# Four modes to a matmul in a spectral layer's mode mixing, a masked eviction behind them, and turning copies that walk runs of four channels

## The chip, the cores and the metric

The kernel runs on all 8 cores of one Trainium2 chip, one sample of the batch on each. The metric is the device time of the slowest core in microseconds. A core has five engines with instruction streams of their own (TensorE for matmuls, VectorE, ScalarE, GpSimd, and SyncE, which issues the transfers) and 16 DMA engines; they meet through semaphores only.

## The reference, cut to what matters

Two spectral layers follow each other on an image of 256 x 256 points with 64 channels; each adds to its input:

```python
x = x + _L0_conv_ref(_gn(x), W_res, b_res, fw0, fw1)   # silu(spectral + X @ W_res + b_res)
x = x + _L1_conv_ref(_gn(x), conv, skip_kernel, skip_bias)   # spectral + x @ skip + bias
# spectral part of layer 0 (modes = 16)
top = einsum('bixy,ioxy->boxy', X_ft[:, :, :16, :16], w0)      # low rows
bot = einsum('bixy,ioxy->boxy', X_ft[:, :, 240:, :16], w1)     # high rows
# spectral part of layer 1
out = einsum('bxyi,xyio->bxyo', x_ft[:, :16, :16, :], w)
```

The Fourier transforms are matmuls with tables of cosines and sines. The two `einsum`s are the *mode mixing*: for each of the 16 x 16 modes (kx, ky) the 64 input channels are multiplied by a 64 x 64 complex matrix of that mode's own. No weight is used twice in a core, so the weights of layer 0 (16 MB of float32) and of layer 1 (8 MB) stream through once.

## The kernel before, in words

There are five stages, each a block with one instruction stream for each engine and a meeting of all engines at its end.

*First pass.* The image comes in by slices of 32 columns; VectorE takes group statistics, TensorE transforms along the height (`dft_h`), ScalarE copies the product out. At half and at the end TensorE transposes the result in eight steps (`turn`), and ScalarE copies each step's PSUM bank into `Yt` (L466; the pattern is made by `turned`). Then come the transform along the width (`dft_w`) and `combine`, which leaves the 256 modes in `Xall`.

*Mixing, layer 0* (`mixing(0, ...)`). VectorE scales the modes by the normalisation and writes them into the tile `modes`, one half of it together with GpSimd (`scale_sign`, lines L657 and L659; GpSimd's half counts up `signs`). The mixing itself goes by eight parts b0 to b7 of 32 modes each. The weights of a part (2 MB in layer 0, 1 MB in layer 1) sit in one of 5 slots (6 in layer 1); in layer 0 the first four are loaded during the first pass, the fifth at the stage's start, the others when a part has been multiplied and its slot is free (SyncE waits on `prod`). In a part TensorE does a matmul for each mode and each sign of the sum, line L828, with 64 columns of weights moving over 4 stationary columns (2 in layer 1) of that mode. Four such matmuls in a row write to the four 32-row groups of a PSUM bank `Op`. ScalarE evicts the even parts (L765), VectorE the odd ones (L633), into `Ob`; ScalarE then takes the sum of squares of every part (L758). Behind b5 and behind b7 TensorE gathers the rows by small matmuls with a table `join` (L791, in layer 0 also L797), ScalarE and VectorE copy them to `Qf`, and the norm goes through a chain of small operations into the scales of the next stage.

*Layer 0 pass.* Chunk by chunk the inverse transform and the skip product (L986, whose first instruction is the first matmul of this stage), the activation, the residual, and the forward transform for the next layer, again with `turn` and `turned` copies at half and at the end (L1084).

*Mixing, layer 1*, as above with one sign, so 32 matmuls a part, and six of the eight parts loaded ahead. *Layer 1 pass*, the inverse transform and the output.

Each engine's order is that of the code. A matmul of float32 stands in the trace as two records, each with a weight load of its own. All transfers go through SyncE's one queue, in the order of issue.

## Time and profile before

| | us |
|---|---|
| median of the two runs shown | 428.48 |
| the two runs | 414.5 and 442.47 |
| the profiled execution | 410.3 |
| span of its slowest core (core 5) | 408.4 |
| spans of the eight cores | 397.4 to 408.4 |

Busy shares of the span on core 5: TensorE 78%, VectorE 63%, ScalarE 53%, GpSimd 22%. All times below are those of core 5 from the start of its span. By the timeline the first pass lasts to 77.6 us, the mixing of layer 0 to 139, the layer 0 pass to 273, the mixing of layer 1 to 300, the layer 1 pass to the end.

A share of busy time is an average over stages with different limits. In the timeline each row has its start, its length and in brackets how long the engine had been idle before it and what ended the idle time; "issue" stands where the engine waited for nothing that the profile shows as a semaphore. The granted clock is the share of full speed that TensorE was given: 1.00 is 2.4 GHz, 0.50 is 1.2 GHz.

### The profile page before, as it was taken

How to read it: one execution, taken by the hardware profiler on the slowest of the kernel's cores; microseconds unless marked ns; L12 is line 12 of the kernel's file. 1: busy time of each engine (PE TensorE's matmuls, PEld its weight loads, DVE VectorE, ACT ScalarE, POOL GpSimd, SP SyncE). 2: the span in 40 equal slices, each digit the busy share in tenths (PEclk: the TensorE clock that was granted, in tenths of full speed). 3: DMA queues.
4: the chain of work that ended last, by engine and by line, in shares of the span. 5: the costliest groups of instructions: out<-in, count | busy, mean ns of one | idle time of the engine just before them, and what ended most of it. 6: DMA issues, size and time to landing. Idle time of an engine off the chain costs nothing. (4 is left out here: it accounts for less than half of the span.)

```text
span 408.4 us, 9165 instructions; the slowest of 8 cores (397.4 to 408.4 us)
## 1 busy us (share of the span) xinstructions
PE 318.7 (78%) x3636; PEld 231.2 (57%) x3636; DVE 256.9 (63%) x821; ACT 216.7 (53%) x362; POOL 88.7 (22%) x82
## 2 busy tenths in 40 slices
PE   0678748555574698998899999674839999999996
PEld 0224214354454497986778775353627777777773
DVE  0099499460000571476894998853179899987775
ACT  1115315511121844786847556533466899977774
POOL 0000000020000116785877789100020000000000
PEclk9989999956587657999999999668685999999999
DMA  7998999999769313595967854706000284444448
GB/s 209 317 338 245 317 333 352 342 335 342 267 199 306 144 57 103 173 303 178 307 223 260 283 180 138 279 8 221 3 2 0 95 318 207 190 171 195 195 197 293
DMA packets 15103, 88.06 MB, mean 216 GB/s; under 512 B 1780, under 2 KB 2388, under 8 KB 7892
## 3 DMA queue, kind: packets, MB, share of 16 engines
q1 hardware_dynamic: 15060, 87.47, 62.8%
q8 instruction: 29, 0.48, 0.5%
q14 instruction: 14, 0.11, 0.1%
HBM read 68.59 MB, written 18.87 MB: 214 GB/s over the span
## 5 line engine op out<-in xcount | busy, mean ns | idle before, releaser
L1093 POOL TENSOR_TENSOR tiles<-tiles,act_out 128x512 f32<-128x512 f32 x64 | 80.4, 1273 | 31.8 <-ACT act_out L1059 31.2
L986 PE MATMUL Rp<-Wskip,xts 128*128 128x128 f32 x512 | 73.0, 288 | 4.9 <-PEq L587 1.8
L986 PEld LDWEIGHTS Rp<-Wskip,xts 128*128 128x128 f32 x512 | 69.3, 201 | 11.3 <-ACT act_out L1059 6.2
L220 DVE BATCH_NORM_STATS2 bst<-tiles 128x6 f32<-128x64 f32 (+1 forms) x352 | 57.4, 241 | 8.9 <-POOL tiles L1093 8.9
L220 DVE BATCH_NORM_STATS2 rows<-tiles 128x6 f32<-128x256 f32 x128 | 42.2, 412 | 25.9 <-DMA tiles<-in_x 25.9
L1059 ACT ACTIVATE act_out<-Rp,itau 128x512 f32<-128x512 f32 x64 | 43.5, 683 | 20.4 <-PE Rp L998 18.9
L1263 DVE SCALAR_TENSOR_TENSOR Tl<-Tp,q,Th 128x512 f16<-128x512 f32 x64 | 47.4, 743 | 10.1 <-ACT Th L1233 10.1
L173 PE MATMUL Yp<-tiles,tab 128*64 128x512 f32 x128 | 33.3, 671 | 24.6 <-DMA Rt<-in_tab_r 13.3
L573 DVE TENSOR_TENSOR S<-Sp,Sh 99x512 f16<-99x512 f32 (+1 forms) x56 | 38.2, 683 | 22.6 <-ACT Sh L566 22.2
L1233 ACT ACTIVATE Th<-Tp,q 128x512 f16<-128x512 f32 x64 | 43.7, 684 | 13.6 <-PE Tp L1196 12.9
L566 ACT ACTIVATE Sh<-Sp,tab 99x512 f16<-99x512 f32 (+1 forms) x56 | 38.1, 685 | 11.0 <-PE Sp L558 9.0
L633 DVE COPY Ob_m<-Op_m 128x512 f32<-128x512 f32 x8 | 5.5, 691 | 55.5 <-PE Op_m L828 55.4
L1196 PE MATMUL Tp<-tab,tiles 128*128 128x128 f32 x256 | 40.2, 283 | 0.1
L173 PEld LDWEIGHTS Yp<-tiles,tab 128*64 128x64 f32 x128 | 9.5, 154 | 46.8 <-issue 16.8
L460 ACT ACTIVATE xts<-Yp 128x512 f32<-128x512 f32 x16 | 9.6, 598 | 46.8 <-PE Yp L173 46.8
L1196 PEld LDWEIGHTS Tp<-tab,tiles 128*128 128x128 f32 x256 | 31.4, 146 | 3.7 <-DVE Tl L1263 0.5
L558 PE MATMUL Sp<-D,rows 96*99 96x64 f16 (+3 forms) x320 | 26.7, 224 | 6.5 <-DVE rows L539 6.5
L558 PEld LDWEIGHTS Sp<-D,rows 96*99 96x99 f16 (+1 forms) x320 | 25.3, 140 | 9.9 <-DVE rows L539 7.3
L530 POOL COPY rows<-rows 32x528 f16<-32x528 f16 (+1 forms) x6 | 5.3, 903 | 101.3 <-ACT rows L521 101.3
L998 PE MATMUL Rp<-S,G 99*128 99x512 f16 x64 | 24.9, 394 | 1.5 <-DVE S L573 1.5
L1212 PE MATMUL Rp<-G,S 93*128 93x256 f16 x128 | 24.7, 274 | 0.0
L1208 PE MATMUL Rp<-Th,Whi 128*128 128x512 f16 x64 | 24.5, 383 | 0.1
(179 smaller groups left out, 439.7 us busy)
## 6 DMA issues: line engine op xcount, KB each, us to landing
tiles<-in_x SPq DMA_DIRECT2D x11, 2048.0 KB, 17.2
xts<-in_xt SPq DMA_DIRECT2D x32, 512.0 KB, 5.2
out<-xts SPq DMA_DIRECT2D x10, 1024.0 KB, 4.1
tiles<-in_fw SPq DMA_DIRECT2D x4, 2048.0 KB, 17.0
more_weights_ahead<-in_fw SPq DMA_DIRECT2D x3, 2048.0 KB, 33.1
S<-in_conv SPq DMA_DIRECT2D x6, 1024.0 KB, 7.1
out<-rows SPq DMA_DIRECT2D x4, 1024.0 KB, 4.0
xts<-in_fw SPq DMA_DIRECT2D x1, 2048.0 KB, 15.5
```

What stands on the lines that cost most here:

```text
L173: last = nc.tensor.matmul(bank[rows * t:rows * t + rows, :], Fh[:, hb, 0:rows], tile[:, hb].rearrange("p (w c) -> p w c", c=C)[:, wide * j ...
L220: return nc.vector.bn_stats(bst[:, st, g, :], tiles.rearrange("p t b (w c) -> p (t b w) c", c=C)[:, :, 2 * g:2 * g + 2])
L558: last = nc.tensor.matmul(bank[0:K3, width * u:width * u + width], Q16[:, o0 + u].rearrange("p a k -> p (a k)"), D16[:, P * half + w0:P * ...
L566: return nc.scalar.activation(Sh[0:K3, n % 2, :].rearrange("p (w o) -> p w o", o=o), bank[0:K3, :].rearrange("p (o w) -> p w o", o=o), ACT ...
L573: return nc.vector.tensor_tensor(S16[0:K3, half, w0:w0 + width, o0:o0 + o], bank[0:K3, :].rearrange("p (o w) -> p w o", o=o), Sh[0:K3, n % ...
L986: last = nc.tensor.matmul(Rp[ch % BR][:, P * i:P * i + P], xts[:, u % XT, P * wp:P * wp + P], Wskip[:, :], start=i == 0, stop=False)
L998: nc.tensor.matmul(Rp[t % BR][:, :], G16[0:K3, P * hb:P * hb + P], S16[0:K3, t // HC, w0:w0 + 8, :].rearrange("p w c -> p (w c)"), start=F ...
L1059: nc.scalar.activation(act_out[:, ch % AO, :], Rp[ch % BR][:, :], ACT.Silu, scale=itau[:, 0:1])\
L1093: nc.gpsimd.tensor_tensor(chunk(ch), chunk(ch), act_out[:, ch % AO, :], ALU.add).then_inc(x1_ready, 1)
L1196: last = nc.tensor.transpose(Tp[t % BT][:, P * i:P * i + P], tiles[:, SLOT1[st], hb, P * wp:P * wp + P], ident)
L1233: nc.scalar.activation(Th[:, t % NT, :], Tp[t % BT][:, :], ACT.Copy, scale=q[:, 0:1]).then_inc(th_ready, 1)
L1263: nc.vector.scalar_tensor_tensor(out=Tl[:, t % NT, :], in0=Tp[t % BT][:, :], scalar=q[:, 0:1], in1=Th[:, t % NT, :], op0=ALU.mult, op1=ALU ...
```

## The change

*Mixing.* One matmul now takes four modes: their 16 stationary columns (8 in layer 1) and their four 64-column weight blocks, 256 columns. Of its 16 x 256 products only the blocks where a mode meets its own weights are wanted. The eviction multiplies by a mask (8 more columns in the table `tab`) that is 1 on those blocks and 0 elsewhere; VectorE does it for all eight parts, and ScalarE keeps the squares. The `join` table has a quarter of its former size, since one stationary serves all four column blocks; the number of join matmuls stays. `modes` in layer 0 has a layout with the four columns of a mode side by side for each sign, which takes three operations for each quarter and half instead of two, and one more subtraction for the mean.

*Turning copies.* `turned` walks the same elements in another order: its innermost run is four neighbouring channels (contiguous in the destination, apart in PSUM) instead of the modes (contiguous in PSUM, apart in the destination). Number and size of the copies stay.

```diff
-    join = [np.zeros((3, 4, 32, 4, 2, 2, M)), np.zeros((1, 4, 32, 4, 2, 2, M))]
+    join = [np.zeros((3, 4, 32, 2, 2, M)), np.zeros((1, 4, 32, 2, 2, M))]
     for layer, kind, ky, s, g in np.ndindex(2, 3, M, 2, 2):
         if (layer and (kind or g)) or (kind and g != kind - 1):
             continue
-        join[layer][kind, ky % 4, s * (2 - layer) + g, ky // 4, 0, s, ky] = 1
-        join[layer][kind, ky % 4, s * (2 - layer) + g, ky // 4, 1, 1 - s, ky] = (1 if s == 0 else -1) * (1 - 2 * g)
+        row = ky % 4 * (4 - 2 * layer) + s * (2 - layer) + g
+        join[layer][kind, ky // 4, row, 0, s, ky] = 1
+        join[layer][kind, ky // 4, row, 1, 1 - s, ky] = (1 if s == 0 else -1) * (1 - 2 * g)
...
+    for layer in range(2):
+        mode = np.arange(P) % 32 // (4 - 2 * layer)
+        mask[mode < 4, 10 + 4 * layer + mode[mode < 4]] = 1
...
-            rows = Yt[half % len(Yt)].rearrange("p j t s c -> p (j t s) c").rearrange("p k (u c) -> p c u k", u=parts)
-            return (rows[:, 4 * g:4 * g + 4],
-                    bank[:, :].rearrange("p (c u k) -> p c u k", c=4, u=parts)[:, :, :, 0:2 * kx])
+            rows = Yt[half % len(Yt)].rearrange("p j t s c -> p (j t s) c").rearrange("p k (u c) -> p u k c", u=parts)
+            return (rows[:, :, :, 4 * g:4 * g + 4],
+                    bank[:, :].rearrange("p (c u k) -> p u k c", c=4, u=parts)[:, :, 0:2 * kx])
...
-                MODES = M * M * (6, 2)[layer]
+                MODES = M * M * (8, 2)[layer]
                 modes = rows_room[:, 0:2 * MODES].bitcast(F32)
-                modes = modes.rearrange("p (m f s) -> p m f s", f=3, s=2) if layer == 0 else modes.rearrange("p (m s) -> p m s", s=2)
+                modes = modes.rearrange("p (k m f s) -> p k m f s", k=2, f=2, s=2) if layer == 0 else modes.rearrange("p (m s) -> p m s", s=2)
...
-                def bring_out(eng, copy, first, done):
-                    for b in range(first, PARTS, 2):
-                        eng.wait_ge(prod, b + 1)
-                        copy(Ob[:, :, 2 * b:2 * b + 2, :],
-                             Op[b % 4][:, :].rearrange("p (i a o) -> p a i o", i=2, a=4)).then_inc(done, 1)
-                        yield b
+                def bring_out(v):
+
+                    own = mask[:, 10 + 4 * layer:14 + 4 * layer].unsqueeze(2).unsqueeze(3).to_broadcast([P, 4, 2, C])
+                    for b in range(PARTS):
+                        v.wait_ge(prod, b + 1)
+                        nc.vector.tensor_tensor(Ob[:, :, 2 * b:2 * b + 2, :],
+                                                Op[b % 4][:, :].rearrange("p (i a o) -> p a i o", i=2, a=4),
+                                                own, ALU.mult).then_inc(out_v, 1)
...
-                    ops.tensor_tensor(modes[:, ms, 1:3, sg], by_mode[:, ms],
-                                      rs[:, 2 * sg:2 * sg + 1].unsqueeze(1).to_broadcast([P, 4 * M, 2]), ALU.mult)
-                    return ops.tensor_tensor(modes[:, ms, 0, sg], by_mode[:, ms, 1],
-                                             rs[:, 2 * sg + 1:2 * sg + 2].to_broadcast([P, 4 * M]), ALU.mult)
+                    plus, minus = rs[:, 2 * sg:2 * sg + 1], rs[:, 2 * sg + 1:2 * sg + 2]
+                    ops.tensor_tensor(modes[:, 0, ms, :, sg], by_mode[:, ms],
+                                      plus.unsqueeze(1).to_broadcast([P, 4 * M, 2]), ALU.mult)
+                    ops.tensor_tensor(modes[:, 1, ms, 1, sg], by_mode[:, ms, 0], plus.to_broadcast([P, 4 * M]), ALU.mult)
+                    return ops.tensor_tensor(modes[:, 1, ms, 0, sg], by_mode[:, ms, 1], minus.to_broadcast([P, 4 * M]), ALU.mult)
...
-                            zeros = [modes[0:C, 0, 1, 0:1]] if layer == 0 else [modes[C * s:C * s + C, 0, s:s + 1] for s in range(2)]
+                            zeros = [modes[0:C, 0, 0, 0, 0:1], modes[0:C, 1, 0, 1, 0:1]] if layer == 0 else [modes[C * s:C * s + C, 0, s:s + 1] for s in range(2)]
...
-                    for _ in bring_out(v, nc.vector.tensor_copy, 1, out_v):
-                        pass
+                    bring_out(v)
...
-                        act.wait_ge(out_a if b % 2 == 0 else out_v, b // 2 + 1)
+                        act.wait_ge(out_v, b + 1)
...
-                    for b in bring_out(act, lambda o, i: nc.scalar.activation(o, i, ACT.Copy), 0, out_a):
+                    for b in range(PARTS):
                         square(b)
-                        square(b + 1)
...
-                        for out_by in (out_a, out_v):
-                            pe.wait_ge(out_by, (k + 8) // 4)
+                        pe.wait_ge(out_v, (k + 8) // 2)
                         for a in some:
                             for k4 in (k, k + 4):
-                                last = nc.tensor.matmul(JOIN[k4][:, 0:4 * C], join[:, 0, a],
+                                last = nc.tensor.matmul(JOIN[k4][:, 0:4 * C], join[:, 0],
                                                         Ob[:, a, k4:k4 + 4, :].rearrange("p k c -> p (k c)"),
...
-                            pe.wait_ge(out_a if b % 2 == 0 else out_v, (b - 4) // 2 + 1)
+                            pe.wait_ge(out_v, b - 4 + 1)
                         for i in range(2):
-                            for ky4 in range(4):
-                                cols = slice(256 * i + C * ky4, 256 * i + C * ky4 + C)
-                                for s in range(SG):
-                                    for t in range(4):
-                                        ky = 4 * ky4 + t
-                                        mode = M * (2 * b + i) + ky
-                                        if layer == 0:
-                                            xv = modes[:, mode, 1 - s:3 - s].rearrange("p s g -> p (s g)")
-                                            w = slots[b % WS].rearrange("p (m s o) -> p m s o", o=C, s=2)[:, M * i + ky, s]
-                                        else:
-                                            xv = modes[:, mode]
-                                            w = slots[b % WS].rearrange("p (m o) -> p m o", o=C)[:, M * i + ky]
-                                        last = nc.tensor.matmul(Op[b % 4][32 * t:32 * t + MR, cols], xv, w,
-                                                                start=s == 0, stop=s == SG - 1)
+                            for s in range(SG):
+                                for t in range(4):
+                                    own = slice(M * (2 * b + i) + 4 * t, M * (2 * b + i) + 4 * t + 4)
+                                    here = slice(M * i + 4 * t, M * i + 4 * t + 4)
+                                    if layer == 0:
+                                        xv = modes[:, s, own].rearrange("p m f s -> p (m f s)")
+                                        w = slots[b % WS].rearrange("p (m s o) -> p m s o", o=C, s=2)[:, here, s]
+                                    else:
+                                        xv = modes[:, own].rearrange("p m s -> p (m s)")
+                                        w = slots[b % WS].rearrange("p (m o) -> p m o", o=C)[:, here]
+                                    last = nc.tensor.matmul(Op[b % 4][32 * t:32 * t + 4 * MR, 4 * C * i:4 * C * i + 4 * C], xv, w,
+                                                            start=s == 0, stop=s == SG - 1)
```

How the order of instructions changes is seen at three places. TensorE in the mixing of layer 0 (`Op_m` are the part's banks; the name behind the arrow is the slot of the weights; `4x64` is rows by columns of the output; `x128` counts instructions, two parts), before:

```order
L828 MATMUL Op_m<-tiles,rows 4x64 x128
L828 MATMUL Op_m<-more_weights_ahead,rows 4x64 x128
L828 MATMUL Op_m<-xts,rows 4x64 x64
L828 MATMUL Op_m<-tiles,rows 4x64 x64
L791 MATMUL Jp_m<-Ob_m,rows 64x256 x8
L797 MATMUL Jp_m<-Ob_m,rows 64x64 x8
L828 MATMUL Op_m<-tiles,rows 4x64 x64
L828 MATMUL Op_m<-more_weights_ahead,rows 4x64 x64
```

and with the change:

```order
L834 MATMUL Op_m<-tiles,rows 16x256 x32
L834 MATMUL Op_m<-more_weights_ahead,rows 16x256 x32
L834 MATMUL Op_m<-xts,rows 16x256 x16
L834 MATMUL Op_m<-tiles,rows 16x256 x16
L799 MATMUL Jp_m<-Ob_m,rows 64x256 x8
L805 MATMUL Jp_m<-Ob_m,rows 64x64 x8
L834 MATMUL Op_m<-tiles,rows 16x256 x16
L834 MATMUL Op_m<-more_weights_ahead,rows 16x256 x16
```

Each part has 16 instructions where it had 64, in the same place and order, and the join stays as it was.

ScalarE at the start of the parts of layer 0 (`Ob_m` is the evicted part, `squares_m` the sums), before:

```order
L337 ACTIVATE t<-e 128x1
L765 ACTIVATE Ob_m<-Op_m 128x4x128
L758 ACTIVATE rows,squares_m<-Ob_m 128x512 x2
L765 ACTIVATE Ob_m<-Op_m 128x4x128
L758 ACTIVATE rows,squares_m<-Ob_m 128x512 x2
```

and with the change:

```order
L344 ACTIVATE t<-e 128x1
L768 ACTIVATE rows,squares_m<-Ob_m 128x512 x8
L779 ACTIVATE rows<-Jp_m 32x64x3 x2
L779 ACTIVATE rows<-Jp_m 32x64x4 x2
L779 ACTIVATE rows<-Jp_m 32x64 x3
```

The four evictions are gone from ScalarE, and the eight squares stand in a row.

VectorE at the end of its norm chain in layer 0, before and after the evictions, before:

```order
L712 TENSOR_TENSOR wn_m<-wn_m,bsum_m 1x1
L714 MEMSET Wskip 128x128
L633 COPY Ob_m<-Op_m 128x4x128 x4
L721 TENSOR_REDUCE norm_m<-squares_m 128x1
L722 TENSOR_TENSOR norm_m<-norm_m,wn_m 128x1
```

and with the change:

```order
L723 TENSOR_TENSOR wn_m<-wn_m,bsum_m 1x1
L725 MEMSET Wskip 128x128
L642 TENSOR_TENSOR Ob_m<-Op_m,tab 128x4x128 x8
L731 TENSOR_REDUCE norm_m<-squares_m 128x1
L732 TENSOR_TENSOR norm_m<-norm_m,wn_m 128x1
```

All eight evictions stand on VectorE, behind the same chain of small operations, and the mask (in `tab`) is a second input.

## Rows read from the trace of the kernel before

**Rows 1.** Page, DMA queues: kind, packets, MB, share of 16 engines.

```profile
q8 instruction: 29, 0.48, 0.5%
```

**Rows 2.** Waits of TensorE, 85 to 133 us: total us, times, longest.

```profile
PE Op_m L828 <- issue: 19.4, 7, 4.9
```

**Rows 3.** Timeline of TensorE, 84 to 133 us: start, us, work, [idle before <-releaser].

```profile
85.07 5.71 PE L828 MATMUL Op_m<-tiles,rows 128*4 128x64 f32 x204 [2.02 <-DVE rows L691]
...
123.02 1.44 PE L828 MATMUL Op_m<-tiles,rows 128*4 128x64 f32 x89 [2.94 <-issue]
...
129.92 2.62 PE L828 MATMUL Op_m<-more_weights_ahead,rows 128*4 128x64 f32 x89 [4.93 <-issue]
```

**Rows 4.** DMA queues, 125 to 129.92 us: packets, MB, share.

```profile
q8 instruction: 1, 0.02, 1.3%
```

**Rows 5.** Timeline of the DMA issues (SP), 77 to 112 us.

```profile
101.45 0.33 SPq L378 DMA_DIRECT2D more_weights_ahead<-in_fw  x1
```

**Rows 6.** DMA, 77 to 112 us: queue share; issues, KB each, us to landing.

```profile
q1 hardware_dynamic: 897, 11.16, 93.8%
...
more_weights_ahead<-in_fw SPq DMA_DIRECT2D x1, 2048.0 KB, 10.4
```

**Rows 7.** Windows: length, busy (records), granted clock, DMA share, GB/s.

```profile
85.00:90.80 5.80, 5.71 (x204) 0.51 1.03 346
123.00:125.00 2.00, 1.97 (x128) 1.00 1.03 324
```

**Rows 8.** Timeline of all engines, 132 to 146 us.

```profile
132.57 0.69 DVE L633 COPY Ob_m<-Op_m 128x512 f32<-128x512 f32 x1 [15.21 <-PE Op_m L828]
...
139.59 1.13 PE L986 MATMUL Rp<-Wskip,xts 128*128 128x128 f32 x8 [1.78 <-PEq L587]
```

**Rows 9.** Timeline of TensorE, 64 to 75 us.

```profile
65.26 1.16 PE L182 MATMUL Tp<-tab,xts 128*128 128x128 f32 x8 [0.70 <-ACT xts L460]
...
72.13 1.07 PE L194 MATMUL Zp<-rows,tab 128*32 128x512 f32 x8 [0.82 <-ACT Yt L466]
```

**Rows 10.** Lines by form, whole span: count, busy us, mean ns, idle.

```profile
L573 DVE TENSOR_TENSOR S<-Sp,Sh 99x512 f16<-99x512 f32 x28 | 19.2, 684 | 21.7 <-ACT Sh L566 21.7
...
L659 DVE TENSOR_TENSOR rows<-Xall,rs_m 128x64 f32<-128x64 f32 x4 | 1.6, 388 | 0.0
```

**Rows 11.** Timeline of TensorE, 273 to 297 us.

```profile
274.02 2.78 PE L828 MATMUL Op_m<-S,rows 128*2 128x64 f32 x128 [1.60 <-DVE rows L691]
...
286.10 2.73 PE L828 MATMUL Op_m<-S,rows 128*2 128x64 f32 x94 [4.47 <-issue]
288.76 3.55 PE L791 MATMUL Jp_m<-Ob_m,rows 128*64 128x256 f32 x16
292.24 1.97 PE L828 MATMUL Op_m<-S,rows 128*2 128x64 f32 x128
```

**Rows 12.** Timeline of VectorE, 273 to 297 us.

```profile
278.04 0.69 DVE L633 COPY Ob_m<-Op_m 128x512 f32<-128x512 f32 x1
```

**Rows 13.** DMA issues, 275 to 284 us.

```profile
S<-in_conv SPq DMA_DIRECT2D x2, 1024.0 KB, 7.3
```

**Rows 14.** Lines by form, whole span: ScalarE copies.

```profile
L466 ACT ACTIVATE Yt<-Tp 128x320 f32<-128x320 f32 x8 | 5.4, 774 | 1.4 <-PE Tp L182 1.4
...
L779 ACT ACTIVATE rows<-Jp_m 32x256 f32<-32x256 f32 x4 | 1.6, 407 | 0.9 <-PE Jp_m L791 0.7
...
L472 ACT ACTIVATE Xall<-Vp 128x512 f32<-128x512 f32 x1 | 0.6, 597 | 2.2 <-PE Vp L212 2.2
```

**Rows 15.** Timeline of all engines, 258 to 265 us.

```profile
258.87 1.95 PE L182 MATMUL Fp<-tab,rows 128*128 128x128 f32 x8 [0.79 <-ACT rows L1084]
259.99 1.91 ACT L1084 ACTIVATE rows<-Fp 128x512 f32<-128x512 f32 x2 [1.27 <-PE Fp L182]
...
261.09 1.98 PE L182 MATMUL Fp<-tab,rows 128*128 128x128 f32 x8 [0.28 <-ACT rows L1084]
```

**Rows 16.** DMA issues, 70 to 150 us.

```profile
Rt<-in_tab_r SPq DMA_DIRECT2D x1, 256.0 KB, 9.2
```

More of the change, by code:

```diff
@@ L64 @@
 XT = 4
+MASKS = 18
 def dft_tables():
@@ L109, in dft_tables @@
             continue
-        join[layer][kind, ky % 4, s * (2 - layer) + g, ky // 4, 0, s, ky] = 1
-        join[layer][kind, ky % 4, s * (2 - layer) + g, ky // 4, 1, 1 - s, ky] = (1 if s == 0 else -1) * (1 - 2 * g)
+        row = ky % 4 * (4 - 2 * layer) + s * (2 - layer) + g
+        join[layer][kind, ky // 4, row, 0, s, ky] = 1
+        join[layer][kind, ky // 4, row, 1, 1 - s, ky] = (1 if s == 0 else -1) * (1 - 2 * g)
     join = [np.ascontiguousarray(j.reshape(len(j), P, -1).transpose(1, 0, 2).reshape(P, -1)).astype(np.float32) for j in join]
-    mask = np.zeros((P, 10))
+    mask = np.zeros((P, MASKS))
     mask[33:66, 1] = 1
@@ L138, in keep @@
             return ctx.enter_context(nc.sbuf_tensor(name, shape, dt))
-        tab = keep("tab", [P, HB * ROWS + 64 + P + 10 + G])
+        tab = keep("tab", [P, HB * ROWS + 64 + P + MASKS + G])
         Fh = tab[:, 0:HB * ROWS].rearrange("p (b k) -> p b k", b=HB)
@@ L143, in program @@
         ident = tab[:, HB * ROWS + 64:HB * ROWS + 64 + P]
-        mask = tab[:, HB * ROWS + 64 + P:HB * ROWS + 64 + P + 10]
-        group = tab[:, HB * ROWS + 64 + P + 10:]
+        mask = tab[:, HB * ROWS + 64 + P:HB * ROWS + 64 + P + MASKS]
+        group = tab[:, HB * ROWS + 64 + P + MASKS:]
         Rt = keep("Rt", [P, 2, 2, P])
@@ L608, in mixing @@
                 kinds = 3 - 2 * layer
-                join = rows_room[:, 2 * MODES + 2 * CH:2 * MODES + 2 * CH + 2 * kinds * 4 * 2 * R2].bitcast(F32)\
-                    .rearrange("p (i a n) -> p i a n", i=kinds, a=4)
+                join = rows_room[:, 2 * MODES + 2 * CH:2 * MODES + 2 * CH + 2 * kinds * 2 * R2].bitcast(F32)\
+                    .rearrange("p (i n) -> p i n", i=kinds)
                 Op = [c.enter_context(nc.psum_tensor(f"Op{i}_m{layer}", [P, CH], F32)) for i in range(4)]
@@ L623, in mixing @@
                 zeroed, dv, pe_s, roots = sem("zeroed"), sem("dve_link"), sem("stat_products"), sem("roots")
-                prod, out_a, out_v, squared = sem("mode_products"), sem("out_act"), sem("out_dve"), sem("squared")
+                prod, out_v, squared = sem("mode_products"), sem("out_dve"), sem("squared")
                 joined_rows, rows_out, signs = sem("rows_joined"), sem("rows_out"), sem("second_sign")
@@ L687, in _ @@
                         if a == 0:
-                            zeros = [modes[0:C, 0, 1, 0:1]] if layer == 0 else [modes[C * s:C * s + C, 0, s:s + 1] for s in range(2)]
+                            zeros = [modes[0:C, 0, 0, 0, 0:1], modes[0:C, 1, 0, 1, 0:1]] if layer == 0 else [modes[C * s:C * s + C, 0, s:s + 1] for s in range(2)]
                             for s, zero in enumerate(zeros):
-                                last = nc.vector.tensor_tensor(zero, zero, mr[C * s:C * s + C, :], ALU.subtract)
+                                rows = slice(0, C) if layer == 0 else slice(C * s, C * s + C)
+                                last = nc.vector.tensor_tensor(zero, zero, mr[rows, :], ALU.subtract)
                             link(last, f"modes{a}")
@@ L796, in join_rows @@
                                 for a in some:
-                                    last = nc.tensor.matmul(bank, join[:, 1 + i, a], Ob[:, a, 0, :], start=a == 0, stop=a == 3)
+                                    last = nc.tensor.matmul(bank, join[:, 1 + i], Ob[:, a, 0, :], start=a == 0, stop=a == 3)
                         return last
@@ L841, in _ @@
                 def _(sp):
-                    sp.dma_start(join.rearrange("p i a n -> p (i a n)"), (tab_join0, tab_join1)[layer]).then_inc(join_in, 16)
+                    sp.dma_start(join.rearrange("p i n -> p (i n)"), (tab_join0, tab_join1)[layer]).then_inc(join_in, 16)
                     for b in range(len(ahead), PARTS):
```

## The prediction, made before the changed kernel was run

> **What bounds the kernel now.** I read the busy shares first: no engine is full over the span, so the limit has to be looked for stage by stage. In the waits of TensorE over the mixing of layer 0, 85 to 133 us, the largest entry is "issue", 19.4 us in 7 waits [rows 2]: the engine stood still and no semaphore was the reason. The timeline shows where: a first run of 204 matmul records, and so on to one from 123.02 us after 2.94 us of nothing and the last, 129.92 us, after 4.93 us of nothing [rows 3]. The reader should see that a part has 128 records and that the stops lie inside parts: 204 is one part and 76 records, and before 129.92 a part had 39 of its 128 done.
>
> What is it waiting for? Not for weights: the last part's were issued at 101.45 us [rows 5] and landed 10.4 us later [rows 6], at 111.85, while its matmuls ran from 124 to 132.5. In the stop before 129.92 the instruction queue brought exactly one packet [rows 4]; over the whole span that queue moved 0.48 MB in 29 packets [rows 1], 16.4 KB each. The run from 123.02 has 89 records and 39 more behind them, each with its weight load: 256 instructions, or 64 bytes each of such a packet. So TensorE waits for its own code: a part's 64 matmuls use up one packet, and the packet stands in line with weights that keep the DMA engines busy to 93.8% [rows 6]. Stop and run are 6.9 us from 123.02 to 129.92, and 5.9 a part on average, (132.57 - 85.07) / 8.
>
> So layer 0's mixing has two limits close to each other: code, which ends it at 132.57, and weights, which would allow an end soon after 111.85.
>
> **The change, part by part.**
>
> *Fewer matmuls, layer 0.* 16 matmuls of 256 columns replace 64 of 64: the same columns, a quarter of the code (32 records a part). At the low clock 204 records took 5.71 us, 28.0 ns each; at the high one 128 took 1.97 us, 15.4 ns each [rows 7]. A part is 128 times that, 3.6 or 1.97 us, if the time goes by columns. That it does I take from the narrow form the kernel already has: 8 records of 512 columns into 32-row groups took 1.07 us, while 8 records of 128 columns over the full width took 1.16 us [rows 9], so four groups run side by side. A packet of code now lasts four parts, 7.9 to 14.4 us, longer than the 5.9 to 6.9 us it takes to come, so the stops go. What is late next are the weights. Parts b0 to b4 run back to back from 85.5; b5 to b7 wait for their transfers, which keep their order and their pace, since the queue is never empty: slots still come free before the transfer ahead has ended. b7 lands at 111.85 and runs at the low clock, as the last run did after its wait, 2.62 us for 89 records [rows 3]: 3.6 us, end 115.4. The end was 132.57 [rows 8], so the gain is 17.1 us. Bounds: with the high clock for b7 the end is 113.8, gain 18.7; with the low clock for all eight parts, 8 x 3.6 = 28.8 from 85.5, plus a join of 4.4 (the 3.55 of layer 1 [rows 11] and a quarter more, as 16 records of a quarter of the columns come on top), 118.7, gain 13.9.
>
> *What follows it.* From the last eviction to the first skip product 7.0 us pass [rows 8], a chain of eviction, squares, norm, roots and copies. The change leaves each link; VectorE evicted b7 before too, in 0.69 us [rows 8]. Masked instead of plain, the eviction is nearest to the two-input operation that VectorE does on a PSUM bank elsewhere, 684 ns for 512 elements [rows 10], so its price is nothing; the other end, if the second input were read at its own turn, is twice that, 0.7 us more on the last part. So all of the gain arrives at the next stage. One cover has to be named: SyncE must see the table `Rt` land before the stage may end, and it stands behind four 512 KB transfers of `xt`. It took 9.2 us [rows 16]. Now these 2.25 MB queue behind b7: at the 346 GB/s of [rows 7] that is 6.5 us, landing at 118.4, against a stage end of 115.4 + 7.0 = 122.4. The cover is 4 us; if `Rt` took its 9.2 us only after the four, it would land at 127, and the stage would lose 4.7.
>
> *Modes.* One more operation of 388 ns [rows 10] for each quarter on VectorE, and one on GpSimd, shift TensorE's start by under 0.5 us. In layer 0 the wait for weights hides it; without that cover it is 0.5. Layer 1 has none.
>
> *Evictions, all on VectorE.* 8 x 0.7 us. In layer 0 parts end at least 1.97 us apart, so VectorE follows; price nothing, and the cover is that distance. In layer 1 VectorE reaches its first eviction only at 278.04 [rows 12], after the norm chain. With four banks b4 waits for b0's eviction, some 278.7, and the eighth eviction cannot end before 278.04 + 8 x 0.72 = 283.8 (0.03 us between two). The weights of b7 set about the same moment: issued when b1 was done, 274.02 + 2.78 = 276.8 [rows 11], landing 7.3 us later [rows 13], 284.1. So the price is at most a few tenths. The Trainium skill, TensorEngine Tiling (Array Packing), section PSUM Bottleneck, advises the other way: PSUM copies may become the limit after tiling, so use both ScalarE and VectorE. By that rule the eight serial evictions would set layer 1's end at 283.8 and no earlier, which is still before the weights.
>
> *Fewer matmuls, layer 1.* Before: start 274.02, last run from 292.24 to 294.2, with a stop of 4.47 us before 286.10 [rows 11]; 20.2 us. After: b0 to b3 by 278 to 281, b4 and b5 behind their evictions by 280.5 to 285, join 3.55 us [rows 11] or half of that at the high clock, b6, and b7 after its weights at 284.1 plus 1 to 1.8 us. Best 285.1, gain 9.1; all at the low clock 291.9, gain 2.3. I take 287, gain 7, nearer to the best, since 128 records after a run without stops took 1.97 us.
>
> *Turning copies.* 320 elements take 774 ns now; 256 elements in runs of four took 407, and 512 in a row 597 [rows 14]. Scaled by elements, that is 373 to 509 for the new copy; I take 460, and 650 for 512 elements, which now take 0.95 us [rows 15]. In the first pass the saved 16 x 0.3 us of ScalarE shortens the last turn by 1.3, hidden, since the weights set the end of layer 0's mixing. At the end of the layer 0 pass two turns take 2.22 us (258.87 to 261.09), of which the copy is 0.95; with 0.65 TensorE's 1.95 for the pair is the limit [rows 15]. That saves 0.27 and, on the last copy, 0.3 to 0.4, on the path to layer 1's mixing: 0.7, between 0 and 1.2.
>
> **Sum.** 17.1 + 7 + 0.7 = 24.8 us from the profiled execution's 410.3: 385.5. Bounds: 13.9 + 2.3 - 0.7 for a dearer eviction = 15.5, or 394.8; 18.7 + 9.1 + 1.2 = 29, or 381.3. That execution lies 4.2 below the faster run shown and 18.2 below their median.
>
> **Rivals.**
> *The stops are not code.* If a stop belonged to a part, for whatever reason, the eight parts would still take 6 to 7 us each and only the copies would gain: 409.6. Against it: the stops lie inside parts and each has its packet. The Trainium skill, Runtime: NRT & Kernel Launch, section Instruction fetch mechanics, says that code comes in 16 KiB blocks, as the rows have it, and that the fetch is mostly hidden, which these rows contradict. By that rule little would change. Chance 0.08.
> *The groups do not run side by side when 16 rows by 256 columns are written.* Then a record costs what it does at full width, 1.16 / 8 = 145 ns for 128 columns [rows 9], 290 for 256; a part 9.3 us, eight 74 us instead of 47.5, and in layer 1 37 instead of 20.2: 26.5 + 16.9 slower, 454. It decides from 6.1 us a part (2,048 KB at 346 GB/s), 190 ns a record, above which TensorE and not the weights sets the pace; below that there is still a gain. For it: the wanted blocks are a quarter of what is written. Against it: 1.07 us for 512 columns. Chance 0.04.
> *TensorE stays at the low clock through both mixings*, because waits for weights take the place of waits for code. That is the upper bound above: 394.8. For it: the granted clock was 0.51 in the first window and changed with each stop. Against it: five parts now run without a stop. Chance 0.13.
> *The stage end of layer 0's mixing is held by `Rt`*: 4.7 us, 390.2. For it: it took 9.2 us for 256 KB. Against it: those were counted from its issue, with other transfers ahead. It is part of the forecast's upper half.
>
> **How the numbers follow.** The forecast has 0.75: 385. A measurement here can tell about 2% from no change. Faster by over 2%: the forecast and the low clock, 0.88. Within 2%: the first rival, 0.08. Slower: the second, 0.04. The range goes from 377 (the lower bound less a per cent for the spread of executions) to 406: 394.8 and 11 more, since the runs shown lie 4.2 and 32 above the profiled execution. It leaves out the two rivals of 409.6 and 454.
>
> **What would show it.** Right: some 2,490 matmul records instead of 3,636; no "issue" stop of over 2 us in the mixing, and TensorE waiting for the transfers of b5 to b7 instead; b7's end at 113 to 116, the first skip product at 120 to 123; in layer 1 some 13 us from first product to last; an eviction of 0.69 to 0.75 us; turning copies of 0.37 to 0.51 us. Wrong: records of over 200 ns apart in a run, stops at the borders of parts, an eviction over 1 us, or a layer 0 pass that gives the gain back while it waits for transfers.

## The result, and the profile after

The changed kernel takes 383.75 us (median of 12 runs), the kernel before 409.48 us in the ten runs beside it (406.68 to 442.47; 414.5 was one of the two shown ahead of the prediction). The ratio is 0.9345, 95% interval [0.9305, 0.9385]: 6.5% faster. Five of the twelve runs show a lower granted clock on one die and are 2 to 5% longer; the ratios here and below leave such runs out (without them the changed kernel's median is some 382 us), the medians do not. The forecast was 385, range 377 to 406. The profiled execution took 384.46 us, against 410.3 before; all times of after are those of core 6, its slowest.

The page of the changed kernel: the span, the busy share of TensorE, the granted clock in tenths over 40 slices, the instruction queue (packets, MB, share).

```profile
span 382.6 us, 6866 instructions; the slowest of 8 cores (374.6 to 382.6 us)
PE 313.1 (82%) x2484; PEld 212.2 (55%) x2484; DVE 263.4 (69%) x834; ACT 204.8 (54%) x354; POOL 89.9 (23%) x86
PEclk9989978977888559999899999668858999999999
q8 instruction: 20, 0.33, 0.3%
```

1,152 matmul records are gone, and with them 9 of the 29 packets of code [rows 1]. Where this shows is the mixing of layer 0. Timeline of TensorE of the changed kernel, 84 to 124 us, with the columns of [rows 3]:

```profile
85.52 6.37 PE L834 MATMUL Op_m<-tiles,rows 128*16 128x256 f32 x64 [2.48 <-DVE rows L702]
91.70 3.64 PE L834 MATMUL Op_m<-more_weights_ahead,rows 128*16 128x256 f32 x64
95.16 1.91 PE L834 MATMUL Op_m<-xts,rows 128*16 128x256 f32 x32
100.13 2.50 PE L834 MATMUL Op_m<-tiles,rows 128*16 128x256 f32 x32 [3.06 <-DMA tiles<-in_fw]
102.56 3.00 PE L799 MATMUL Jp_m<-Ob_m,rows 128*64 128x256 f32 x16
...
106.42 1.92 PE L834 MATMUL Op_m<-tiles,rows 128*16 128x256 f32 x32
112.36 3.19 PE L834 MATMUL Op_m<-more_weights_ahead,rows 128*16 128x256 f32 x32 [4.02 <-DMA more_weights_ahead<-in_fw]
...
122.32 2.05 PE L992 MATMUL Rp<-Wskip,xts 128*128 128x128 f32 x8 [2.98 <-PEq L594]
```

A part is 32 records, so 64 are two. Five parts (b0 to b4) run without a stop from 85.52 to 97.07. The two stops left are at the border of a part, before b5 and before b7, and both name a transfer; b6 does not wait, as its weights land while the join runs. The waits of TensorE over 84 to 116 us (total us, times, longest) say the same; the 19.4 us of "issue" [rows 2] have no row any more:

```profile
PE Op_m L834 <- DMA more_weights_ahead<-in_fw: 4.0, 1, 4.0
PE Op_m L834 <- DMA tiles<-in_fw: 3.1, 1, 3.1
PE Op_m L834 <- DVE rows L702: 2.5, 1, 2.5
```

b7 ends at 115.5, where it ended at 132.5 (129.92 + 2.62 [rows 3]), and the first skip product comes 6.8 us later.

By stage, from the timelines (before: core 5; after: core 6; the medians are over all eight cores of each profiled execution):

| | before | after | medians, before to after |
|---|---|---|---|
| first matmul of the mixing, layer 0 | 85.1 | 85.5 | |
| end of b7, layer 0 | 132.5 | 115.5 | 131.3 to 114.0 |
| first skip product | 139.6 | 122.3 | |
| layer 0 pass, to the mixing of layer 1 | 134.4 | 135.1 | 132.1 to 130.5 |
| mixing of layer 1, first to last product | 20.2 | 11.3 | 18.1 to 11.2 |
| span | 408.4 | 382.6 | |

The mixing of layer 1 after, timeline of TensorE, for [rows 11]:

```profile
257.47 2.80 PE L834 MATMUL Op_m<-S,rows 128*8 128x256 f32 x32 [1.60 <-DVE rows L702]
260.01 2.78 PE L834 MATMUL Op_m<-xts,rows 128*8 128x256 f32 x32
262.60 1.92 PE L834 MATMUL Op_m<-S,rows 128*8 128x256 f32 x32
264.45 1.95 PE L799 MATMUL Jp_m<-Ob_m,rows 128*64 128x256 f32 x16
266.33 1.05 PE L834 MATMUL Op_m<-S,rows 128*8 128x256 f32 x16
267.67 1.05 PE L834 MATMUL Op_m<-S,rows 128*8 128x256 f32 x16 [0.29 <-DMA S<-in_conv]
```

The stop of 4.47 us is gone, b7 waits 0.29 us for its weights, and the join takes 1.95 us instead of 3.55: in the windows of this stage the granted clock is 0.61 from 257.4 to 261.8 us and 1.00 from 261.8 to 270.

The masked eviction and the turning copies by form, whole span of the changed kernel (columns of [rows 10]):

```profile
L642 DVE TENSOR_TENSOR Ob_m<-Op_m,tab 128x512 f32<-128x512 f32 x16 | 10.7, 688 | 23.2 <-PE Op_m L834 23.1
L473 ACT ACTIVATE Yt<-Tp 128x320 f32<-128x320 f32 x8 | 3.5, 438 | 1.9 <-PE Tp L189 1.9
L1090 ACT ACTIVATE rows<-Fp 128x512 f32<-128x512 f32 x16 | 9.6, 597 | 16.4 <-PE Fp L180 12.7 <-PE Fp L189 3.7
```

A masked eviction costs 688 ns, as the plain one did. A copy of 320 elements fell from 774 ns [rows 14] to 438, one of 512 from 0.95 us [rows 15] to 0.60, what 512 elements in a row take.

### The profile page after: what moved, and what is told of

It is laid out like the page before. It is cut to its first block and busy times, and to the rows that moved or that the text cites. A ratio compares the mean times of both kernels' runs of the same rounds, so it can differ in the third digit from the quotient of the medians.

```text
span 382.6 us, 6866 instructions; the slowest of 8 cores (374.6 to 382.6 us)
## 1 busy us (share of the span) xinstructions
PE 313.1 (82%) x2484; PEld 212.2 (55%) x2484; DVE 263.4 (69%) x834; ACT 204.8 (54%) x354; POOL 89.9 (23%) x86
## 5 line engine op out<-in xcount | busy, mean ns | idle before, releaser
L992 PE MATMUL Rp<-Wskip,xts 128*128 128x128 f32 x512 | 74.9, 293 | 5.7 <-PEq L594 3.0
L992 PEld LDWEIGHTS Rp<-Wskip,xts 128*128 128x128 f32 x512 | 71.5, 206 | 11.2 <-issue 6.3
L227 DVE BATCH_NORM_STATS2 bst<-tiles 128x6 f32<-128x64 f32 (+1 forms) x352 | 57.3, 241 | 11.2 <-POOL tiles L1099 11.2
L227 DVE BATCH_NORM_STATS2 rows<-tiles 128x6 f32<-128x256 f32 x128 | 42.3, 410 | 25.8 <-DMA tiles<-in_x 25.7
L180 PE MATMUL Yp<-tiles,tab 128*64 128x512 f32 x128 | 36.4, 724 | 24.0 <-DMA Rt<-in_tab_r 13.1
L1065 ACT ACTIVATE act_out<-Rp,itau 128x512 f32<-128x512 f32 x64 | 43.6, 685 | 20.9 <-PE Rp L1004 19.4
L180 PEld LDWEIGHTS Yp<-tiles,tab 128*64 128x64 f32 x128 | 10.3, 166 | 48.5 <-issue 19.1
L768 ACT ACTIVATE rows<-Ob_m 128x512 bf16<-128x512 f32 x16 | 10.0, 625 | 35.7 <-DVE Ob_m L642 35.7
L642 DVE TENSOR_TENSOR Ob_m<-Op_m,tab 128x512 f32<-128x512 f32 x16 | 10.7, 688 | 23.2 <-PE Op_m L834 23.1
```

Source lines behind the costliest of these rows:

```text
L180: last = nc.tensor.matmul(bank[rows * t:rows * t + rows, :], Fh[:, hb, 0:rows], tile[:, hb].rearrange("p (w c) -> p w c", c=C)[:, wide * j ...
L227: return nc.vector.bn_stats(bst[:, st, g, :], tiles.rearrange("p t b (w c) -> p (t b w) c", c=C)[:, :, 2 * g:2 * g + 2])
L992: last = nc.tensor.matmul(Rp[ch % BR][:, P * i:P * i + P], xts[:, u % XT, P * wp:P * wp + P], Wskip[:, :], start=i == 0, stop=False)
L1065: nc.scalar.activation(act_out[:, ch % AO, :], Rp[ch % BR][:, :], ACT.Silu, scale=itau[:, 0:1])\
```

## The experiments

Two theories. **A**: the stops were the fetch of TensorE's code; fewer matmuls take them away, and what is left of the limit are the weights' transfers. **B** (the rival): the gain comes from something else in the change, the turning copies, the lighter join and the evictions, or from how transfers fall. All ratios are against the kernel before.

### Four narrow matmuls in place of each wide one

The changed kernel, with its mask, join, modes and copies, but each matmul of 256 columns written as four of 64:

```diff
-for s in range(SG):
+for m, s in ((m, s) for m in range(4) for s in range(SG)):
     for t in range(4):
-        matmul(Op[b % 4][32 * t:32 * t + 4 * MR, 4 * C * i:4 * C * i + 4 * C], xv, w, ...)
+        matmul(Op[b % 4][32 * t:32 * t + 4 * MR, 4 * C * i + C * m:4 * C * i + C * m + C], xv, w[:, m], ...)
```

> The changed kernel with each matmul of 256 columns issued as four of 64 columns with the same 16 stationary columns: the same products, the masked eviction, the new layout and the new turning copies stay, only the number of matmuls in the mixing is that of the kernel before (128 records a part in layer 0). Theory A, TensorE waits for its own code: stops of 2 to 5 us with one packet of the instruction queue in each come back, b7 of layer 0 ends near 131 to 133 instead of 115.5, layer 1's mixing takes 16 to 20 us instead of 11.2, and the time is 405 to 410, some 25 above the changed kernel. Theory B, the gain came from the evictions, the layout or the stationary's width: the time stays within 3 us of 383.

Measured: 407.27 us, ratio 0.9944 [0.9909, 0.9979]. Columns, products and evictions are those of the changed kernel; only the number of instructions is back. Its waits of TensorE from 85 to 136 us, and the instruction queue on its page:

```profile
PE Op_m L834 <- issue: 20.2, 7, 4.0
q8 instruction: 29, 0.48, 0.5%
```

29 packets and 20.2 us of "issue" in 7 waits, where it was 19.4 in 7 before the change [rows 2]. In the stretch of these waits the instruction queue brings 7 packets, in the kernel before as well (85 to 133 us), as many as there are stops. b7 of layer 0 ends at 132.3 in the median of the cores; the mixing of layer 1 takes 20.0 us on the core profiled and 15.3 in the median. So the count of instructions alone (and with it that of the weight loads) carries nearly the whole gain. Theory A holds, B falls, but for the half per cent that is left.

### The kernel before, with less weight traffic

```diff
-load_weights(sp, layer, b, slots[b % WS], w_in[b % WS])
+some = PART_WEIGHTS[0] // 8 if layer == 0 else PART_WEIGHTS[1]
+sp.dma_start(slots[b % WS][:, 0:some], (fw, conv)[layer][b][:, 0:some]).then_inc(w_in[b % WS], 16)
```

> The kernel before, with the weights of the parts b4 to b7 of layer 0 loaded only to an eighth (the other seven eighths of these four parts' weights are whatever lies in the slot), so that the DMA engines are nearly idle from 86 us on. The same code on TensorE. Theory A1, a packet of code comes late because it stands in line with weights: the stops shrink from 2.3 to 4.9 us to 1 to 1.5 us, and b7 ends at 85 + 8 x 3.5 to 4.5 = 113 to 121. Theory A2, the fetch has a fixed delay of its own: the stops stay, b7 ends near 132.

Measured: 398.22 us in one run. Timeline of TensorE in the mixing of layer 0, three of its stops, and the windows (length; busy us and records of TensorE, its weight loads, VectorE, ScalarE, GpSimd; granted clock; DMA share; GB/s) of a stretch with little traffic and of the longest stop:

```profile
92.91 1.97 PE L828 MATMUL Op_m<-more_weights_ahead,rows 128*4 128x64 f32 x127 [1.43 <-issue]
96.52 0.96 PE L828 MATMUL Op_m<-more_weights_ahead,rows 128*4 128x64 f32 x54 [1.65 <-issue]
...
119.21 2.61 PE L828 MATMUL Op_m<-more_weights_ahead,rows 128*4 128x64 f32 x89 [5.48 <-issue]
```

```profile
92.00:104.00 12.00, 5.91 (x382) 5.40 (x382) 0.69 (x1) 3.36 (x8) 0.00 (x0) 1.00 0.24 71
113.80:119.20 5.40, 0.00 (x0) 0.00 (x0) 0.00 (x0) 0.77 (x3) 0.00 (x0) 0.98 0.98 329
```

In all TensorE waits 13.8 us in 6 stops, where it was 19.4 in 7. Four of them take 1.4 to 1.9 us, in a stretch where the DMA engines are busy to 0.24; the one before 100.24 takes 1.75 us while no packet at all moves (98.49 to 100.24, share 0.00). So the stops shrank, as A1 has it, but not to 1 to 1.5 us: a part of each does not come from other transfers, as A2 has it. With `x` and `xt` under way, at 0.98, the longest is 5.48 us. That the packet stood in line there is the likely reason, but a busy queue alone does not make a stop long: the one before 111.77 took 1.53 us at a share of 1.03. Taking the weights away moved the other transfers forward into the later parts, so b7 still ended at 121.8.

### The changed kernel, with less weight traffic

The same edit in the changed kernel; seven eighths of the weights of b4 to b7 are left out here too.

> The changed kernel with the weights of b4 to b7 of layer 0 loaded to an eighth only (their products are wrong by that). Theory (the weights' transfers are what is left of the limit in the mixing of layer 0): the eight parts run back to back, 1.9 to 3.2 us each; b7 ends at 101 to 108 us, and the time is 8 to 13 us shorter than the changed kernel's, 371 to 376. Rival (one packet of code for every four parts is still late): stops of 2 us and more without a transfer of weights, b7 ends at 108 to 113, and the time is 377 to 381.

Measured: 371.83 us, ratio 0.9091 [0.9024, 0.9159]. Timeline of TensorE, core 2:

```profile
85.86 6.47 PE L834 MATMUL Op_m<-tiles,rows 128*16 128x256 f32 x64 [2.49 <-DVE rows L702]
...
97.32 1.91 PE L834 MATMUL Op_m<-tiles,rows 128*16 128x256 f32 x32
99.16 1.95 PE L799 MATMUL Jp_m<-Ob_m,rows 128*64 128x256 f32 x16
...
103.70 1.91 PE L834 MATMUL Op_m<-more_weights_ahead,rows 128*16 128x256 f32 x32
```

No stop between 85.86 and b7's end at 105.6. So the transfers are what is left of the limit in the changed kernel, worth some 10 us (the difference of the two ratios, 0.0254, of 409.5), and code is hidden: the 20 packets are still fetched, and none stops TensorE in the mixing.

### The old turning copies in the changed kernel, and the new ones in the kernel before

```diff
-rows = Yt[half % len(Yt)]....rearrange("p k (u c) -> p u k c", u=parts)
+rows = Yt[half % len(Yt)]....rearrange("p k (u c) -> p c u k", u=parts)
...
```

The changed kernel with the old pattern:

> The changed kernel with the turning copies of the kernel before. By the prediction's terms the last turn of the first pass is 1.3 us longer and hidden by the weights, so b7 of layer 0 ends where it did, 115 to 116, and the end of the layer 0 pass is 0.7 to 1.0 us longer: in all 0.7 to 1 us slower than the changed kernel. Rival, the first pass's turn is on the path as well: 2 to 2.5 us slower, with b7 of layer 0 ending 1.3 later.

Measured: 385.49 us, ratio 0.9409 [0.9363, 0.9455], which overlaps with the changed kernel's [0.9305, 0.9385]; the difference is not settled by the times. The trace of its core 6 shows where it lies:

```profile
87.53 6.55 PE L834 MATMUL Op_m<-tiles,rows 128*16 128x256 f32 x64 [2.48 <-DVE rows L702]
...
114.48 3.31 PE L834 MATMUL Op_m<-more_weights_ahead,rows 128*16 128x256 f32 x32 [4.73 <-DMA more_weights_ahead<-in_fw]
```

The mixing begins 2.0 us later than with the new copies, and b7's weights come 2.1 us later too, so its start moves from 112.36 to 114.48. Over the four cores whose b7 ends last, it ends at 115.9 to 118.0, against 114.8 to 116.6; in the median of all eight the mixing begins 1.6 us later and b7 ends 0.8 later. The turn itself is 1.2 us longer on this core (6.61 from its first product to the next transform, 5.41 with the new copies); the rest of the 2.0 lies ahead of it, where executions differ. So the first pass's last turn is not hidden in the changed kernel, though it does not show in full.

The kernel before with the new pattern:

> The kernel before with nothing but the new turning copies (runs of four channels). Theory (the copies save about 1.4 us in the last turn of the first pass and 1.0 us at the end of the layer 0 pass, and in the kernel before the former is swallowed by the stops for code that follow): 0.5 to 2 us faster, 407.5 to 409, mixing of layer 0 begins 1.3 us earlier; end of the layer 0 pass shorter by 0.7 to 1. Rival (both turns stand on the path here too): 2 to 3 us, 406.5 to 407.5.

Measured: 407.31 us, ratio 0.9958 [0.9927, 0.9988]: 1.7 us, 0.5 to 3.0. The time alone does not separate the two; the trace does. The mixing of layer 0 begins 1.4 us earlier in the median over the cores, but its b7 ends at 132.1 (131.3 before the change): the stops for code swallow the earlier turn. The layer 0 pass is 1.8 us shorter, 130.3 against 132.1. Its last turn takes 4.27 to 4.53 us instead of 5.46 to 5.49 and the stretch from the half turn to it 39.9 to 40.0 instead of 40.2 and more, together 1.2 to 1.5; the rest is within what the cores differ by. The whole is as much as the four-narrow-matmuls kernel gained (0.9944): mask, join and layout of the modes have no price that these intervals, of 0.3% to either side, would show.

### ScalarE takes the even parts' evictions

```diff
-for b in range(PARTS):                      # VectorE
+for b in range(1, PARTS, 2):
+for b in range(0, PARTS, 2):                # ScalarE
+    for a in range(4):
+        activation(Ob[:, a, 2 * b:2 * b + 2, :], Op[b % 4]...[:, a], ACT.Copy, scale=mask[:, 10 + 4 * layer + a:11 + 4 * layer + a])
```

> The changed kernel with the even parts evicted by ScalarE (four scaled copies of 128 elements a part, the mask's column as the scale) and the odd ones by VectorE. Theory, the evictions are off the path, since the weights set the end of both mixings: within 1 us of the changed kernel. Rival, the eight serial evictions on VectorE set layer 1's end (both engines should share them): layer 1's mixing gets 1 to 2 us shorter than 11.2.

Measured: 384.09 us, ratio 0.938 [0.9333, 0.9426]. The mixing of layer 1 takes 10.8 to 12.8 us over the cores (10.8 to 12.0 with VectorE alone). Its evictions by form:

```profile
L778 ACT ACTIVATE Ob_m<-Op_m,tab 128x128 f32<-128x128 f32 x32 | 9.1, 365 | 12.8 <-PE Op_m L842 12.8
L642 DVE TENSOR_TENSOR Ob_m<-Op_m,tab 128x512 f32<-128x512 f32 x8 | 5.5, 692 | 28.8 <-PE Op_m L842 28.8
```

No difference that the intervals tell: VectorE's eight evictions in a row were not the limit. The Trainium skill, TensorEngine Tiling (Array Packing), section PSUM Bottleneck, advises both engines; here the times with both and with one cannot be told apart.

### Can the weights come sooner?

Four tries on the changed kernel. First, `xt` and `Rt` issued only after the seventh part, `Rt` ahead of `xt`:

```diff
-sp.wait_ge(prod, WS)
+sp.wait_ge(prod, PARTS - 1)
+sp.dma_start(Rt[:, :, :, :], tab_r[1]).then_inc(tables, 16)
 for u in range(XT):
     load_xt(sp, u)
-sp.dma_start(Rt[:, :, :, :], tab_r[1]).then_inc(tables, 16)
```

> The changed kernel with SyncE holding the four transfers of xt and the table Rt of layer 0's mixing back until b6 is multiplied (before: until b4 is), and Rt ahead of xt. Theory, xt shares the DMA engines with the weights of b7 (b7 landed 7.5 us after b6 where others took 6.2): b7 lands 0.7 to 1.3 us earlier, and the time is 0.5 to 1.3 us shorter. Rival, the engines serve transfers in the order of issue and lose nothing: b7 lands where it did, no change.

Measured: 382.68 us, 0.9332 [0.9287, 0.9376]. In the four cores that end last b7 ends at 115.8 to 116.7, no earlier than 114.8 to 116.6. So the transfers issued behind the weights are not what made these late. The reason given for the try does not stand in the trace of the changed kernel either: there b7's weights land 6.6 us after b6's (112.3 and 105.7), not 7.5.

Second, each part's weights in two halves with semaphores of their own, each half loaded when the same half of the slot is free:

```diff
+for h, (free, there) in enumerate(((halfway, w_in), (prod, w_second))):
     if b >= WS:
-        sp.wait_ge(prod, b - WS + 1)
-    load_weights(...)
+        sp.wait_ge(free, b - WS + 1)
+    part = slice(PART_WEIGHTS[layer] // 2 * h, PART_WEIGHTS[layer] // 2 * (h + 1))
+    sp.dma_start(slots[b % WS][:, part], (fw, conv)[layer][b][:, part]).then_inc(there[b % WS], 16)
...
```

> The changed kernel with the weights loaded within a mixing (b4 to b7 of layer 0, b6 and b7 of layer 1) in two halves with a semaphore each, the first half of a slot refilled when the first half of its part is multiplied. Theory: the bubble in the weights at 90 to 92 us (17 packets of 16 KB where 41 to 46 are usual) comes from b5 being issued only when b0 is done, and goes, 1.2 us; and half of b7 is multiplied while the other half lands, 1.6 us of its 3.2; in layer 1 0.5. In all 2.5 to 3.3 us shorter. Rival, b7's end is set by the landing of its last half alone and the bubble was jitter: 1.6 to 2.

Measured: 382.48 us, 0.9337 [0.9293, 0.9381]. Timeline of TensorE, core 2:

```profile
108.73 1.06 PE L837 MATMUL Op_m<-more_weights_ahead,rows 128*16 128x256 f32 x16 [1.98 <-DMA more_weights_ahead<-in_fw]
111.74 1.91 PE L837 MATMUL Op_m<-more_weights_ahead,rows 128*16 128x256 f32 x16 [1.95 <-DMA more_weights_ahead<-in_fw]
...
116.12 2.83 PE L800 MATMUL Jp_m<-Ob_m,rows 128*64 128x256 f32 x12
```

b7 is cut in two, its second half ends at 113.6, and in the four late cores b7 ends at 113.6 to 114.7, some 1.5 us sooner. Some is given back: the join behind it runs 2.83 us where it took 1.52 with the whole parts, and from b7's end to the skip product 7.1 us pass instead of 6.8. In the median of the cores the skip product comes 1.3 us sooner, and the layer 0 pass behind it takes 1.0 us more; why is not settled. The difference to the changed kernel is within the interval.

Third, both edits together:

> Both edits together. Theory: the gains add, 3 to 4.5 us shorter than the changed kernel, near 379 to 380. Rival, with b7 ending earlier the landing of Rt or of the first xt sets the end of the stage: no more than the halves alone.

Measured: 382.41 us, 0.9336 [0.9298, 0.9373]; b7 at 113.4 to 114.4 in the late cores. Not measurable either.

Fourth, 28 matmuls on constants between b6 and b7, so that TensorE is busy while it waits:

> The changed kernel with 28 additional matmuls of 16 x 256 on constants between b6 and b7 of layer 0, into the free bank of b7 and overwritten by it, so that TensorE does not stand idle while it waits for b7's weights. Theory: the wait takes the clock to its low level and b7 costs 3.2 us instead of 1.95; with the additional work b7 takes 2 to 2.2 us, 1 to 1.2 us shorter in all. Rival, the additional matmuls end after the weights have landed, or the clock falls all the same: no change or 0.5 to 1.5 us longer.

Measured: 389.48 us, ratio 0.9326 [0.9272, 0.9379], from three of the six runs (380.73 to 382.98 us). Timeline of TensorE, core 2, and the window of b7 (columns as above):

```profile
109.86 3.20 PE L816 MATMUL Op_m<-tab,ones 128*16 128x256 f32 x56
114.38 1.92 PE L838 MATMUL Op_m<-more_weights_ahead,rows 128*16 128x256 f32 x32 [1.32 <-DMA more_weights_ahead<-in_fw]
```

```profile
114.30:116.30 2.00, 1.92 (x32) 0.84 (x32) 0.00 (x0) 0.00 (x0) 0.00 (x0) 1.00 1.03 322
```

b7 runs at a granted clock of 1.00, 1.92 us instead of 3.19, on this core. Over the late cores b7 ends at 113.7 to 116.3, against 114.8 to 116.6, and in the median of all at 112.5 against 114.0; that is too little to be told in the time.

None of these four beats the changed kernel by more than its interval.

## Why the prediction was right, and which steps missed

**The cause: shown.** The first term took the stops to be code, and the four narrow matmuls, with everything else of the change in place, bring them and the time back. The Trainium skill, Runtime: NRT & Kernel Launch, section Instruction fetch mechanics, has code come in blocks of 16 KiB, as the packets of [rows 1] do; that the fetch is mostly hidden holds for the changed kernel, not for the one before, with 19.4 us of stops [rows 2].

**The end of layer 0's mixing: right in size.** Forecast 115.4, measured 115.5, with b7 at the low clock (the window from 112.36 to 115.5 has 0.58) and landing at 112.3, against 111.85. b7 took 3.19 us where 3.6 were forecast, which made up for the later landing. The reason given for the landing was wrong in one step: "their order and their pace, since **the queue is never empty**". It did run nearly empty. Windows of the changed kernel, columns as above:

```profile
86.00:89.00 3.00, 3.00 (x36) 1.35 (x32) 2.79 (x12) 0.00 (x0) 1.91 (x6) 0.50 0.95 371
90.00:92.00 2.00, 2.00 (x32) 0.97 (x28) 1.08 (x5) 0.72 (x2) 0.00 (x0) 0.73 0.51 139
92.00:100.00 8.00, 5.07 (x96) 2.52 (x88) 2.72 (x4) 2.89 (x8) 0.00 (x0) 1.00 1.01 356
```

b5's transfer was issued at 89.18, when b0 gave its slot back, and b4's was by then nearly through: 139 GB/s from 90 to 92 us, at 0.51, between stretches at 0.95 and 1.01. What was missing cost some 1.2 of these 2 us ((356 - 139) / 356). With the weights in halves, where the next transfer is issued at 85.57, the same window of that kernel has 328 GB/s:

```profile
90.00:92.00 2.00, 2.00 (x44) 1.11 (x40) 0.69 (x1) 1.38 (x5) 0.00 (x0) 1.00 0.99 328
```

**The first pass's turn: wrong.** It was costed at nothing, "hidden, since the weights set the end". Timeline of TensorE, after, for [rows 9]:

```profile
66.70 4.89 PE L189 MATMUL Tp<-tab,xts 128*128 128x128 f32 x32 [0.70 <-ACT xts L467]
72.11 1.06 PE L201 MATMUL Zp<-rows,tab 128*32 128x512 f32 x8 [0.53 <-ACT Yt L473]
```

From the first turn to the next transform it is now 72.11 - 66.70 = 5.41 us, where it was 72.13 - 65.26 = 6.87 [rows 9]: 1.5 saved (1.2 in the median of the cores), forecast 1.3, but the weights hang on it: b5's transfer waits for b0, and b0 for the turn. With the old copies the start of the mixing and b7's weights came 2 us later together on the core profiled, and b7 ended 0.8 later in the median. On paper this did not show because it stood against two things on the other side: the 0.46 us of the third operation on the modes, which the forecast had also taken for hidden (the wait ahead of the first product is 2.48, where it was 2.02 [rows 3]), and the half-empty queue. Cover by a transfer is no cover where the transfer waits for the same work.

**What follows the mixing: right.** 6.8 us from b7's end to the skip product (forecast 7.0), an eviction of 688 ns. `Rt` was to land at 118.4, with 4 us to spare. In the DMA issues of 85 to 115.5 us (KB each, us to landing) it took twice what it did [rows 16], from an issue at 99.46:

```profile
Rt<-in_tab_r SPq DMA_DIRECT2D x1, 256.0 KB, 19.8
```

That is 119.3, 3.0 us ahead of the stage's end. The rival did not come, but the cover is thin.

**Layer 1: the mechanism right, the term mis-sized.** Forecast 7 (287 for its end, between 285.1 and 291.9), measured 8.9 on the two profiled cores, of which the eight cores' medians show 6.9. Two things: the profiled core of before was the worst of its eight (20.2, median 18.1), and the clock. The forecast kept the join at 3.55 or half of it and b7 at 1 to 1.8; the first four parts ran mostly at the low clock, and all from 261.8 on at the full one, where the join took 1.95 and b7 1.05. The evictions were not the limit, as argued: with both engines it is the same time.

**Turning copies of the layer 0 pass: somewhat under-sized.** Forecast 0.7. Timeline of TensorE, after, for [rows 15]:

```profile
243.27 3.75 PE L189 MATMUL Fp<-tab,rows 128*128 128x128 f32 x16 [0.79 <-ACT rows L1090]
247.80 1.94 PE L201 MATMUL Sp<-rows,tab 128*32 128x512 f32 x8 [0.78 <-ACT rows L1090]
```

and of the transform before:

```profile
264.36 1.94 PE L194 MATMUL Sp<-rows,tab 128*32 128x512 f32 x8 [1.28 <-ACT rows L1084]
```

From the first turn to the next transform 4.53 us, where it was 264.36 - 258.87 = 5.49: 0.96 saved, and 0.24 more at the half turn, which takes 10.75 instead of 10.99 up to the transform behind it. In the median the pass is 1.6 shorter. On the core profiled it is not: it lost 2.41 us in one wait for `xt`, the low clock behind it (window: granted 0.50), and the pass took 135.1 us.

```profile
186.94 2.05 PE L992 MATMUL Rp<-Wskip,xts 128*128 128x128 f32 x8 [2.41 <-DMA xts<-in_xt]
```

The kernel before had a wait of 1.52 us at the same place, and in the changed kernel the passes of the eight cores run from 129.6 to 135.1. Which core meets it, and why, is not settled; nothing here shows that the change makes it longer.

**The sum.** 17.1 + 7 + 0.7 = 24.8 was forecast for the profiled pair; it was 408.4 - 382.6 = 25.8: 17.3 up to the skip product, 8.9 in layer 1, 0.3 in the rest, less 0.7 in the pass. It fits partly by luck, as misses of a microsecond or two stood against each other.

**The rivals.** That the stops are not code fell with the narrow matmuls. That the groups do not run side by side fell with 1.91 us for 32 records, 60 ns each, where 190 was the limit. TensorE did not stay at the low clock: the runs from 95.16 and 106.42 us, 1.91 and 1.92 us a part, are at the high one. Nor had the clock of the kernel before "changed with each stop": behind the stop of 2.94 us, 128 records ran at 1.00 [rows 7]. Stops at the borders of parts had been named as a sign of being wrong; the two that came each name a transfer of weights, which had been named as a sign of being right.

## What to carry to other kernels

A stop inside a run of like instructions, without a semaphore, is to be set beside the instruction queue: if each stop has its packet and the run between two is as many instructions as a packet holds, fewer and wider instructions are the first thing to try. Test it by splitting the instructions again with all else left as it is. And before a saving is called hidden behind a transfer, ask what that transfer waited for: here it waited for a slot that the saved work gave back.

## What the runs showed of the hardware

- A fetch of code shows even where the DMA engines are idle: 1.75 us of stop at a share of 0.00, 1.4 to 1.9 us for each part of 64 matmuls in a stretch of 12 us at 0.24, and in one place 5.48 us at 0.98. With 32 records to a part instead of 128, none is seen.
- Copying with four neighbouring channels innermost, contiguous in the destination and apart in PSUM, costs what a copy in a row does: 597 ns for 512 elements. The turned order of the same elements, apart in the destination, took 0.95 us.
- A multiplication with a mask that is broadcast along two dimensions took 688 ns for 512 elements of a PSUM bank, the plain copy 0.69 us [rows 8].
- A matmul of 16 columns stationary and 256 moving, in four row groups, took no more for its wanted and unwanted products together than four narrow ones: 1.91 us a part at a granted clock of 1.00, where 128 records of 64 columns took 1.97 [rows 7].
